# Expert loop of a mixture-of-experts FFN: two token groups per step, with activations of 128x1024 instead of 128x512

## What was changed

A step of the loop is now one expert with two heads, a pair of units. `ps_w1` still has four banks. Phase 0 fills them with hidden blocks 0 and 1 of both heads, phase 1 with blocks 2 and 3. One activation covers one hidden block of both heads, which have the same bias, so it reads two banks at once. `hmid_bf` keeps its size, with block and head exchanged. The first phase of the next pair stands in TensorE's order after both heads' w2 and `ps_gb` matmuls.

```diff
-                hmid_bf = FE(nc.sbuf_tensor(f"hmid{call}", [128, 2, 4, TILE], BF16))
+                hmid_bf = FE(nc.sbuf_tensor(f"hmid{call}", [128, 4, 2, TILE], BF16))
...
-                    units = [(ex, g) for ex in range(NE) for g in range(NG)]
-
-                    def w1_emit(uu):
-                        exu, gu = units[uu]
-                        for m in range(4):
-                            P.add("pe", lambda e, ex=exu, g=gu, m=m: e.matmul(
-                                ps_w1[:, m, :], w1v[:, ex, 128 * m:128 * (m + 1)], h_bf[:, g, :],
+                    dus = [(ex, 2 * gp) for ex in range(NE) for gp in range(NG // 2)]
+
+                    def w1_phase(duu, ph):
+                        exu, g0u = dus[duu]
+                        for j in range(4):
+                            m = 2 * ph + j // 2
+                            gg = g0u + (j % 2)
+                            P.add("pe", lambda e, ex=exu, g=gg, m=m, j=j: e.matmul(
+                                ps_w1[:, j, :], w1v[:, ex, 128 * m:128 * (m + 1)], h_bf[:, g, :],
                                 start=True, stop=True),
-                                reads=[WREG, B(pfx + f"h{gu}")], writes=[PSW1[m]])
-
-                    w1_emit(0)
-                    for u, (ex, g) in enumerate(units):
-                        par = u % 2
-                        for m in range(4):
-                            P.add("act", lambda e, ex=ex, m=m, par=par: e.activation(
-                                out=hmid_bf[:, par, m, :], in_=ps_w1[:, m, :], func=AF.Gelu,
-                                bias=b1c[:, ex, m:m + 1]),
-                                reads=[PSW1[m], B("cst")], writes=[B(pfx + f"hm{par}_{m}")])
-                        if u + 1 < len(units):
-                            w1_emit(u + 1)
...
+                                reads=[WREG, B(pfx + f"h{gg}")], writes=[PSW1[j]])
+
+                    w1_phase(0, 0)
+                    for du, (ex, g0) in enumerate(dus):
+                        for h2 in range(2):
+                            P.add("act", lambda e, ex=ex, h2=h2: e.activation(
+                                out=hmid_bf[:, h2, :, :], in_=ps_w1[:, 2 * h2:2 * h2 + 2, :],
+                                func=AF.Gelu, bias=b1c[:, ex, h2:h2 + 1]),
+                                reads=[PSW1[2 * h2], PSW1[2 * h2 + 1], B("cst")],
+                                writes=[B(pfx + f"hm0_{h2}"), B(pfx + f"hm1_{h2}")])
+                        w1_phase(du, 1)
...
+                        for par in range(2):
+                            g = g0 + par
+                            for k in range(4):
+                                P.add("pe", lambda e, ex=ex, k=k, par=par: e.matmul(
+                                    ps_w2[:, par, :], w2v[:, ex, k, :], hmid_bf[:, k, par, :],
+                                    start=(k == 0), stop=(k == 3), skip_group_check=True),
+                                    reads=[WREG, B(pfx + f"hm{par}_{k}")], writes=[PSW2[par]])
+                            P.add("pe", lambda e, ex=ex, g=g, sel=sel: e.matmul(
+                                ps_gb[:], sel[:, ex, :], ghat_fm[:, g, :], start=True, stop=True),
+                                reads=[B(pfx + "sel"), B(pfx + f"ghfm{g}")], writes=[PSGB])
+                            P.add("dve", lambda e, par=par: e.tensor_copy(
+                                out=gb_bf[:, par, :], in_=ps_gb[:]),
+                                reads=[PSGB], writes=[B(pfx + f"gb{par}")])
+                        if du + 1 < len(dus):
+                            w1_phase(du + 1, 0)
```

More of the change, by code:

```diff
@@ new lines, in emit_ffn @@
+                    w1_phase(0, 0)
[7 more added lines that the diff above has]
+                        w1_phase(du, 1)
+                        for h2 in range(2):
+                            P.add("act", lambda e, ex=ex, h2=h2: e.activation(
+                                out=hmid_bf[:, 2 + h2, :, :], in_=ps_w1[:, 2 * h2:2 * h2 + 2, :],
+                                func=AF.Gelu, bias=b1c[:, ex, 2 + h2:3 + h2]),
+                                reads=[PSW1[2 * h2], PSW1[2 * h2 + 1], B("cst")],
+                                writes=[B(pfx + f"hm0_{2 + h2}"), B(pfx + f"hm1_{2 + h2}")])
+                        for par in range(2):
[13 more added lines that the diff above has]
+                            w1_phase(du + 1, 0)
+                        for par in range(2):
+                            g = g0 + par
+                            P.add("dve", lambda e, par=par: e.tensor_tensor(
+                                out=tmpe[:, par, :], in0=ps_w2[:, par, :], in1=gb_bf[:, par, :],
+                                op=ALU.mult),
+                                reads=[PSW2[par], B(pfx + f"gb{par}")], writes=[B(pfx + f"tmpe{par}")])
+                            P.add("pool" if (ex % 2 == 0) else "dve",
+                                  lambda e, g=g, par=par: e.tensor_tensor(
+                                      out=comb[:, g, :], in0=comb[:, g, :], in1=tmpe[:, par, :],
+                                      op=ALU.add),
+                                  reads=[B(pfx + f"tmpe{par}"), B(pfx + f"comb{g}")],
+                                  writes=[B(pfx + f"comb{g}")])
```

## What the kernel has to compute

```python
def _L0_ffn_ref(x, Wm, bm, expert_emb, W1, b1, W2, b2, Wo, bo):
    h = x @ Wm + bm
    t = h.reshape(bs * L_ * H, HD)              # H = 8, HD = 128
    logits = t @ expert_emb                     # 16 experts
    w = jax.nn.softmax(logits, axis=-1)
    topw, topi = jax.lax.top_k(w, K)            # K = 2
    hmid = jax.nn.gelu(jnp.einsum('td,edi->tei', t, W1) + b1, approximate=False)
    eo = jnp.einsum('tei,eio->teo', hmid, W2) + b2      # 128 -> 512 -> 128
    sel = jnp.take_along_axis(eo, topi[:, :, None], axis=1)
    comb = (sel * topw[:, :, None]).sum(axis=1)
    return comb.reshape(bs, L_, d) @ Wo + bo
...
x = x + 0.5 * ffn(layernorm(x))
x = x + attn(layernorm(x))
x = x + 0.5 * ffn(layernorm(x))
```

## Baseline

| What | Before |
|---|---|
| time, median of two runs | 9554.36 us (9531.18 to 9577.55) |
| time of the profiled execution | 9468.98 us |
| its span on the slowest core, core 0 | 9467.4 us |
| spans of all cores | 9379.0 to 9467.4 us |
| busy: TensorE matmul (PE) | 6831.0 us, 72% |
| busy: VectorE (DVE) | 5211.4 us, 55% |
| busy: ScalarE (ACT) | 5204.0 us, 55% |
| busy: GpSimd (POOL) | 1263.4 us, 13% |
| mean granted TensorE clock, core 0 | 0.800 |
| chain that ended last: TensorE, VectorE | 70%, 15% of the span |

### Profiler output for the unedited kernel

How to read it: one execution, slowest core, us unless ns; L and a number is a source line. 1 busy time by engine, 2 the same in 40 slices (tenths; PEclk the granted TensorE clock), 3 DMA queues, 4 the chain that set the end, 5 groups by cost and what they waited for, 6 DMA issues and landing times.

```text
span 9467.4 us, 119150 instructions; the slowest of 8 cores (9379.0 to 9467.4 us)
## 1 busy us (share of the span) xinstructions
PE 6831.0 (72%) x26104; PEld 2378.2 (25%) x26104; DVE 5211.4 (55%) x10233; ACT 5204.0 (55%) x8984; POOL 1263.4 (13%) x1112
## 2 busy tenths in 40 slices
PE   2979797979788796444444344597988879797977
PEld 0323232323232231111111111132322223232322
DVE  2556565656565664443444444465656656565656
ACT  0949494948577594111111011395866849494957
POOL 0202020212111120000000000121111212020211
PEclk8868697979898897656665655697988979797978
DMA  4000000000000001000000000200000000000001
GB/s 72 1 1 1 1 1 1 1 1 1 1 1 1 1 1 23 1 1 0 0 1 0 1 1 1 36 1 1 1 1 1 1 1 1 1 1 1 1 1 72
DMA packets 5745, 55.10 MB, mean 6 GB/s; under 512 B 1973, under 2 KB 2102, under 8 KB 2134
## 3 DMA queue, kind: packets, MB, share of 16 engines
q0 software_dynamic: 2544, 30.55, 1.9%
q1 hardware_dynamic: 2534, 16.93, 0.5%
HBM read 61.12 MB, written 16.78 MB: 8 GB/s over the span
## 4 chain that ended last, share of the span: by engine, by line
PE 70%; DVE 15%; issue 7%; ACT 4%; DMA 2%; DVEq 1%; POOL 1%; ACTq 0%; POOLq 0%; SPq 0%
PE ps_w L424 25%; PE ps_w L440 19%; PE ps_gb L444 7%; PE ps_a L632 3%; PE ps_w L346 2%; PE ps_w L463 2%; PE ps_w L361 1%; PE ps_at L754 1%; PE ps_b L693 1%; DVE atm L758 1%; DVE ghat_fm L411 1%; PE ps_w L408 1%; DVE lg_f L358 1%; DVE xn_bf L340 1%; DVE tmp L337 1%
## 5 line engine op out<-in xcount | busy, mean ns | idle before, releaser
L433 ACT ACTIVATE hmid<-ps_w,b1c 128x512 bf16<-128x512 f32 x8192 | 4764.4, 753 | 57.8 <-PE ps_w L424 55.3
L424 PE MATMUL ps_w<-h_bf,wreg 128*128 128x512 bf16 x8192 | 2485.9, 392 | 19.9 <-ACT hmid L433 17.0
L440 PE MATMUL ps_w<-hmid,wreg 128*128 128x512 bf16 x8192 | 2163.2, 387 | 0.0
L447 DVE CAST gbbf<-ps_gb 128x512 bf16<-128x512 f32 x2048 | 1416.8, 692 | 1227.9 <-PE ps_gb L444 1213.6
L455 POOL TENSOR_TENSOR comb<-comb,tmpe 128x512 bf16<-128x512 bf16 x1024 | 1178.8, 1151 | 5787.6 <-DVE tmpe L450 5787.6
L450 DVE TENSOR_TENSOR tmpe<-ps_w,gbbf 128x512 bf16<-128x512 f32 x2048 | 1417.2, 692 | 291.5 <-DVE gbbf L447 184.7
L424 PEld LDWEIGHTS ps_w<-h_bf,wreg 128*128 128x128 bf16 x8192 | 639.8, 98 | 1645.0 <-issue 1437.7
L440 PEld LDWEIGHTS ps_w<-hmid,wreg 128*128 128x128 bf16 x8192 | 793.6, 98 | 713.2 <-issue 182.7
L444 PE MATMUL ps_gb<-ghat_fm,sel_sb 16*128 16x512 bf16 x2048 | 801.8, 392 | 0.0
L711 ACT ACTIVATE lam<-p_sb 128x256 f32<-128x256 f32 x64 | 26.6, 416 | 1016.5 <-DVE p_sb L707 1016.5
L375 ACT ACTIVATE w_tm<-w_tm 128x512 f32<-128x512 f32 x16 | 10.1, 629 | 1004.1 <-DVE w_tm L371 1004.1
(11 more groups left out here) (149 smaller groups left out, 4289.2 us busy)
## 6 DMA issues: line engine op xcount, KB each, us to landing
xo<-ostage SPq DMA_DIRECT2D x8, 2048.0 KB, 9.5
wreg<-w POOLq DMA_DIRECT2D x4, 2048.0 KB, 22.1
xbf<-xin POOLq DMA_DIRECT2D x2, 4096.0 KB, 54.0
wreg<-wm POOLq DMA_DIRECT2D x2, 2048.0 KB, 40.1
wreg<-wo POOLq DMA_DIRECT2D x2, 2048.0 KB, 15.4
wreg<-wq POOLq DMA_DIRECT2D x1, 1024.0 KB, 10.6
wreg<-wk POOLq DMA_DIRECT2D x1, 1024.0 KB, 16.6
wreg<-wv POOLq DMA_DIRECT2D x1, 1024.0 KB, 22.2
```

Source lines behind the costliest of these rows:

```text
L424: P.add("pe", lambda e, ex=exu, g=gu, m=m: e.matmul(ps_w1[:, m, :], w1v[:, ex, 128 * m:128 * (m + 1)], h_bf[:, g, :], start=True, stop=Tru ...
L433: P.add("act", lambda e, ex=ex, m=m, par=par: e.activation(out=hmid_bf[:, par, m, :], in_=ps_w1[:, m, :], func=AF.Gelu, bias=b1c[:, ex, m: ...
L440: P.add("pe", lambda e, ex=ex, k=k, par=par: e.matmul(ps_w2[:, par, :], w2v[:, ex, k, :], hmid_bf[:, par, k, :], start=(k == 0), stop=(k = ...
L447: P.add("dve", lambda e, par=par: e.tensor_copy(out=gb_bf[:, par, :], in_=ps_gb[:]), reads=[PSGB], writes=[B(pfx + f"gb{par}")])
```

## Timing with the edit

The edit cost 24.9% of the run time.

| What | After |
|---|---|
| time, median of 11 runs | 11759.47 us (11725.75 to 11799.99) |
| time before, median of 10 runs | 9562.22 us (9405.08 to 9677.03) |
| ratio, of undisturbed runs | 1.2491, 95% interval 1.2449 to 1.2533 |
| time of the profiled execution | 11767.75 us |
| its span on the slowest core, core 7 | 11766.0 us |

The account below looks back on a forecast made before the run. ScalarE's Gelu activations were taken to bound the loop at 4822 us; 1024 pairs of 6.3 us make 6450 us, plus 1630, or 11180 us. With a small clock cost the likeliest was 11300 us, range 10850 to 12000.

Parts of the forecast that it names:

- ScalarE bounds the loop, and the wider activation makes its step 1.00 us: Expert loop: Gelu activations bound the kernel; doubling each turns a 0.578 us step into 1.00 us, 4.0 us per pair.
- The next w1 matmuls stand behind all w2 work, so ScalarE waits for nine matmuls: After a pair's last activation: TensorE issues one w2, ps_gb, four w2, ps_gb, two w1 before ScalarE may start again.
- The hole is 2.3 us: ScalarE's idle time between pairs: about 0.1 + 8 x 0.213 + 0.49 = 2.3 us.
- A pair takes 6.3 us: Expert loop after the change: 6.3 us per pair, over 1024 pairs 6450 us instead of 4822.
- The clock stays high for the most part, a small cost: TensorE idles over a third of the loop, likely leaving its clock high; at 0.81 throughout, the time would be 11700.
- The loops took 4822 us: Expert loops before the change: 8192 Gelu activations take 4764.4 us plus 57.8 us idle before them.
- If TensorE's chain hides behind ScalarE, 8920 us: Strongest opposite case: only the 0.62 us saved per pair is left, 630 us in all; faster was given 3%.

Follow-up runs that it names:

- e4_order_spread: Changed kernel with a second hidden buffer and a pair's 18 matmuls spread over its four activations, w2 working on the pair before: 9117.4 and 9127.87 us.
- e5_gate_128_rows: Changed kernel with the gate matmul over 128 rows instead of 16, the 112 new ones set to zero: 11621.41 us in one run.

## Review

### Why the prediction was right about the direction and 460 us short

The main cause is shown: after a pair's last activation TensorE must issue nine matmuls in order (w2, gate, four w2, gate, two w1) before ScalarE has anything to read, and ScalarE idles 2.79 us per pair at the full clock (granted clock 1.00), 2859 us over the kernel, where it idled 58 us before. With the same wide activations and matmuls, but TensorE's order spread over the four activations and a second hidden buffer, that idle time was 65 us and the kernel took 9117 us, against 11759 us with the changed order and 9400 us before the change. The second buffer without the new order took 11822 us and so gives nothing by itself.

- **"ScalarE bounds the loop, and the wider activation makes its step 1.00 us": right.** The step between wide activations is 1.005 us at the full clock. ScalarE's work on Gelu fell from 4764 to some 4239 us. From 0.577 us for 512 columns (2.31 / 4, before the change) to 1.005 us for 1024 are 0.43 us, the 426 ns that the prediction had taken. Only the four in a row end at 4.13 us and not 4.0, because nothing covers the end of the last, which takes 1.12 us in full.
- **"The next w1 matmuls stand behind all w2 work, so ScalarE waits for nine matmuls": right**, and the trace shows this very sequence in every pair.
- **"The hole is 2.3 us": the term that was mis-sized; it is 2.79 us.** It was added up from an estimate of 0.1 us to the first matmul, eight steps of 0.213 us and 0.49 us until ScalarE starts. The step of 0.213 us is that between two w2 matmuls. But the four steps into and out of the two gate matmuls take 0.31, 0.31, 0.36 and 0.30 us, 1.28 us in all instead of 0.85, and the first matmul starts after 0.15 us. With the gate matmul made 128 rows high instead of 16, and all waits kept, the first two of these steps fell to 0.21 us and the last to 0.22. The 0.36 also holds a short wait, for VectorE's copy of the first gate out of the only `ps_gb` buffer, which the prediction left out; with 128 rows it grew and made that step 0.46 us. The timeline before the change had the long step to be read: from 1301.90, where four w2 matmuls began, to the gate matmul at 1302.85 are 0.95 us, and three steps of 0.213 leave 0.31 for the fourth. The prediction took the step from inside the uniform group.
- **"A pair takes 6.3 us": 6.92 us at the full clock**, by 0.49 us of hole and 0.13 us of ScalarE's tail; 0.62 us x 1024 = 635 us.
- **"The clock stays high for the most part, a small cost": right, and smaller than allowed.** The mean granted clock of the cores was 0.839 to 0.850 in the profiled run after the change, and 0.799 to 0.813 in the one before. That TensorE's idle time is what leaves it high was the author's guess; no run isolates the cause. The activations after the change take 4239.4 us of busy time (overlaps counted once) and 2859.5 us of idle time, 7098.9 us. The last pairs of the 16 loops have no hole behind them; with 16 x 2.79 us added, the mean pair is 6.98 us, so the clock adds some 0.06 us per pair, about 60 us where 120 had been allowed. Stretches of the loop at 0.81 are there and have pairs of 7.35 us, far fewer than those at 1.00 with 6.92.
- **"The loops took 4822 us": right.** They take 7098.9 us after the change, 2277 more, and that is nearly all of what the spans differ by (11766.0 - 9467.4 = 2299).
- The sum started from 9554 us, the median of two executions, while its terms were read from one of 9469 us, 85 us less. This, the clock's 60 us too much and the 45 us of the missing last holes hid part of the 635 us: the time was missed by 460 us only, and that much is luck.
- **"If TensorE's chain hides behind ScalarE, 8920 us": no case of the change, but of the work.** With TensorE's matmuls spread over the activations the kernel reached 9117 us: there a pair costs about 4.3 us, and it is TensorE and not ScalarE that bounds it (18 matmuls, 14 steps of 0.215 and 4 of 0.32 us = 4.3 us). The 0.62 us that ScalarE saves per pair can't be had in full, for TensorE needs 4.3 and ScalarE only 4.0.

Width was not harmless in the changed order. With the activations split back to 128x512 and nothing else changed the kernel took 11563 us, 1.7% less: ScalarE worked 610 us more and waited 806 us less. With wide activations alone, in the old order (a kernel that leaves out the second block's own bias), it took 9454 us against 9400: a unit took 2.34 us at the full clock with wide activations and 2.31 with narrow ones. So in the two orders where both widths were run, merging by itself gained nothing. In the spread order a unit takes about 2.15 us, less than the 2.31 that ScalarE needs with narrow activations, so there the width should pay; the spread order with narrow activations wasn't run, and this stays an estimate.

### What to carry to other kernels

When a step is made larger, count what each engine must issue in order between the last result of one step and the first operand of the next, and price that chain by the steps at exactly these places, not by the fastest in a uniform group. Moving a block ahead of another may only move the hole (2.8 us became 1.9 at another place); what closed it here was to hand out the other engine's work in portions about as long as the instruction that they hide behind. Before merging instructions of the busiest engine, see how far the next one is behind: here ScalarE needed 2.31 us per unit and TensorE 2.15 us at best.

### What the runs showed of the hardware

- Between a matmul of 16 rows and its neighbours of 128 rows the step was 0.30 to 0.32 us on either side at the full clock (timelines of the changed kernel, from 1706.79, and of e4_order_spread, from 2502.92), against 0.215 between matmuls of 128 rows (and 0.36 where the gate matmul waited for VectorE's copy); its weight load, and that of the matmul behind it, began with the matmul they belong to or at most 0.04 us before. Filled up with zeros to 128 rows (e5_gate_128_rows, from 2100.11) the steps were 0.21 to 0.22 us, and the loads began 0.21 to 0.22 us ahead, except at the second gate matmul, which waits for VectorE's copy.
- Semaphore waits that were already met cost next to no step in e4_order_spread: with w1 and w2 matmuls alternating by twos, the w1 matmuls with waits of their own, the steps from 2500 to 2510 away from the gate matmuls were 0.215 us, and 0.235 at most.
- The Gelu activations that read two banks of PSUM in one instruction showed no cost of their own: back to back, 1024 columns took 1.005 us (changed kernel, 1702.51 to 1704.52 for two) and 512 columns 0.577 (2.31 / 4, before the change), and the 0.43 us between them is what 512 further columns cost in Exp activations that read no PSUM (213 ns for 256, from the 416 and 629 ns in the earlier trace rows).
